# Memory attention: the softmax exponential and row sums on ScalarE, the key sums in the update matmul, and a new order around them

### Which function is being tuned?

```python
def step(carry, seg):
    mem, z = carry
    qq, kk, vv = seg
    sigma_q = jax.nn.elu(qq) + 1.0
    scores = jnp.einsum('bhsk,bhtk->bhst', qq, kk) / scale
    scores = jnp.where(causal_mask, scores, -jnp.inf)
    att_dot = jax.nn.softmax(scores, axis=-1) @ vv
    att_mem = sigma_q @ mem / (sigma_q @ z)
    sigma_k = jax.nn.elu(kk) + 1.0
    delta = vv - sigma_k @ mem / (sigma_k @ z)
    mem_new = mem + jnp.einsum('bhsk,bhsv->bhkv', sigma_k, delta)
    z_new = z + sigma_k.sum(axis=-2, keepdims=True).transpose(0, 1, 3, 2)
    att = beta * att_mem + (1.0 - beta) * att_dot
    out = att.reshape(Bsz, SEG, H * DV) @ Wo
    return ((mem_new, z_new), out)
```

### What does the change do?

The change touches only `phase_memory_attention`.

- Softmax: VectorE no longer subtracts the row maximum. ScalarE makes the negated, scaled maximum of the four 64-column rows (`neg_max`), and runs four exponentials of 64 columns each, with that as bias and with the row sum accumulated. VectorE's reduction for the row sum goes.
- Key sums: `neg_delta` has a 129th column that holds -1, so the update matmul also yields the sums of sigma of the keys, and VectorE's update adds all 129 columns of `memory`. `z_step`, its reduction and `step_sums` go.
- PSUM: `update_ps` and `out_ps` now begin at the same place in the two banks of `rows_ps`; before they had a half of each bank.
- Order: on PE the transposes of the probabilities come after the third projection unit. On DVE the first projection unit comes ahead of `att_part`. On POOL the values are weighed at the start of a pair, one pair later than before. The weights of the next group are split by ACT in the pair ahead of the switch pair, and by DVE one part there and two in the switch pair; before all were in the switch pair.

```diff
@@ -356,8 +355,8 @@
         proj_ps = m.ps("proj_ps", [P, 2, W])
         scores_y_ps = m.ps("scores_y_ps", [P, 2, D])
         scores_ps, y_ps = scores_y_ps[:, 0, :], scores_y_ps[:, 1, :]
-        rows_ps = m.ps("rows_ps", [P, 2, 2, COUPLES, DH])
-        update_ps, out_ps = rows_ps[:, :, 0], rows_ps[:, :, 1]
+        rows_ps = m.ps("rows_ps", [P, 2, 512])
+        update_ps, out_ps = (rows_ps[:, :, 0:COUPLES * n].rearrange("p x (i d) -> p x i d", d=n) for n in (DH + 1, DH))
         turn_ps = m.ps("turn_ps", [P, G, P])
         read_ps = m.ps("read_ps", [P, 2, 512])
 
@@ -416,6 +415,8 @@
                 self.c2 = b if ends else self.c + 2
                 self.first = kind == "first" and self.slot == 0
                 self.switch = kind == "switch" and b == 1
+                self.before_switch = kind == "switch" and b == 0 and p == 1
+                self.has_values_before = not (kind == "first" and self.slot == 0 or kind == "last" and self.slot == 3)
                 self.has_next_half = not (kind == "last" and b == 1)
                 self.has_second_next = kind != "last"
                 self.has_next_pair = not (kind == "last" and self.slot == 3)
@@ -541,6 +542,12 @@
                 weigh_values(0, 0, p)
 
             def pair(x):
+                probs_ready.wait_alone(pool, pool_passed, x.n)
+                if x.has_values_before:
+                    if x.switch and x.p == 1:
+                        beta_rest_loaded.wait(pool, x.g + 1)
+                    h, b, p = x.before
+                    weigh_values(h + 1, 1 - b, p)
                 if x.has_second_next:
                     if x.p == 0:
                         projected.wait_alone(pool, pool_passed, x.h)
@@ -551,10 +558,6 @@
                     beta_loaded.wait(pool, x.g)
                 pool.tensor_tensor(weighted_memory[:], from_memory[:], beta[:].unsqueeze(1).to_broadcast([P, 2, COUPLES, DH]),
                                    ALU.mult).then_inc(memory_weighted.sem, 1)
-                if x.has_next_half:
-                    if x.switch and x.p == 0:
-                        beta_rest_loaded.wait(pool, x.g + 1)
-                    weigh_values(x.h + 1, 1 - x.b, x.p)
 
             pairs(pool, pair)
 
@@ -710,14 +713,14 @@
                     turn_att(x.n - 1)
                 next_unit(1)
                 retrieve(x, ODD)
+                if x.slot == 0 and not x.first:
+                    project_out(x.q - 1, range(0, HEADS))
+                next_unit(2)
                 probs_ready.wait(pe, x.n)
                 att_lo_ready.wait_before(pe, x.n)
                 for i in range(COUPLES):
                     mm = pe.transpose(turn_ps[:, i, :], probs[:, i, :, :].rearrange("p b c -> p (b c)"), core.ident[:])
                 mm.then_inc(probs_turned.sem, 1)
-                if x.slot == 0 and not x.first:
-                    project_out(x.q - 1, range(0, HEADS))
-                next_unit(2)
                 update(x.n, ODD)
                 if x.has_next_pair:
                     turn_sigma(x.n + 1, x.next_h, x.next_b, 1 - x.p)
@@ -802,22 +805,25 @@
                     if x.has_next_half:
                         unit(x.h + 1, 1 - x.b, 3 * x.p + u)
 
-                if x.switch and x.p == 0:
-                    projected.wait(act, x.h)
-                    split_weights(x.g + 1, 0)
                 sigma_turned.wait(act, x.n)
                 act.activation(sigma_k[:].rearrange("p s i d -> p (s i d)"), turn_ps[:].rearrange("p a b -> p (a b)"),
                                ACT.Copy).then_inc(sigma_k_ready.sem, 1)
-                lowered.wait(act, x.n)
-                act.activation(probs[:], probs[:], ACT.Exp, scale=DH ** -0.5).then_inc(exps_ready.sem, 1)
-                if x.switch and x.p == 0:
-                    split_weights(x.g + 1, 1)
+                max_ready.wait(act, x.n)
+                act.activation(neg_max[:], row_max[:], ACT.Copy, scale=-DH ** -0.5).then_inc(neg_ready.sem, 1)
+                neg_ready.wait(act, x.n)
+                flat = probs[:].rearrange("p i b c -> p (i b) c")
+                for at in range(G):
+                    e = act.activation(flat[:, at, :], flat[:, at, :], ACT.Exp, bias=neg_max[:, at:at + 1], scale=DH ** -0.5,
+                                       accum_out=row_sum[:, at:at + 1])
+                e.then_inc(exps_ready.sem, 1)
                 next_unit(0)
+                if x.before_switch:
+                    split_weights(x.g + 1, 0)
                 if not x.first:
                     att_part(x.n - 1, x.quad_before, (x.slot - 1) % 4)
-                if x.switch and x.p == 0:
-                    split_weights(x.g + 1, 2)
                 next_unit(1)
+                if x.before_switch:
+                    split_weights(x.g + 1, 1)
                 probs_turned.wait(act, x.n)
                 act.activation(probs_t[:].rearrange("p i b c -> p (i b c)"), turn_ps[:, 0:COUPLES, :].rearrange("p a b -> p (a b)"),
                                ACT.Copy).then_inc(probs_t_ready.sem, 1)
@@ -825,6 +831,8 @@
                 if x.slot == 0 and not x.first:
                     copy_y(x.q - 1)
                 next_unit(2)
+                if x.before_switch:
+                    split_weights(x.g + 1, 2)
 
             pairs(act, pair)
             att_part(LAST_N, LAST_Q, 3)
@@ -861,8 +869,6 @@
                     last = dve.scalar_tensor_tensor(out=places[:, :, PLACE[0][seg], :], in0=by_head(x)[:, 0, :, seg], scalar=0.0,
                                                     in1=by_head(e)[:, 0, :, seg], op0=ALU.max, op1=ALU.add)
                 last.then_inc(sigma_ready.sem, 1)
-                sigma_ready.wait(dve, h, s + 1)
-                dve.reduce_sum(z_step[b][:, half], sigma_kt[b][:, half], AX_X).then_inc(z_ready.sem, 1)
 
             def retrieval(x, seg):
 
@@ -873,7 +879,7 @@
                     dve.reciprocal(inv_den[:], read_ps[:, :, DH:3 * (DH + 1):DH + 1]).then_inc(den_ready.sem, 1)
                 den_ready.wait(dve, x.n, seg + 1)
                 for i in range(COUPLES):
-                    last = dve.scalar_tensor_tensor(out=neg_delta[:, i, :], in0=read_of(key_read(i))[:, 0:DH],
+                    last = dve.scalar_tensor_tensor(out=neg_delta[:, i, 0:DH], in0=read_of(key_read(i))[:, 0:DH],
                                                     scalar=inv_den[:, 0, i:i + 1],
                                                     in1=v[x.b][:, x.p, seg, i, :], op0=ALU.mult, op1=ALU.subtract)
                 last.then_inc(delta_ready.sem, 1)
@@ -882,24 +888,16 @@
                 dve.memset(memory[:, :, :, 0:DH], 0.0)
                 return dve.memset(memory[:, :, :, DH], 1.0 / DH)
 
-            def step_sums(x, seg):
-                for a in range(2):
-                    z = memory[:, a, :, DH]
-                    dve.tensor_tensor(z, z, z_step[x.b][:, :, x.p, PLACE[a][seg]], ALU.add)
-
             def update(x, seg):
-                ends = seg == ODD and x.group_ends
-                if not ends:
-                    step_sums(x, seg)
                 updated.wait(dve, x.n, seg + 1)
-                if ends:
+                if seg == ODD and x.group_ends:
                     reset_memory().then_inc(memory_ready.sem, 1)
                 elif seg == EVEN:
-                    dve.tensor_tensor(memory[:, :, :, 0:DH], memory[:, :, :, 0:DH], update_ps, ALU.subtract).then_inc(memory_ready.sem, 1)
+                    dve.tensor_tensor(memory[:], memory[:], update_ps, ALU.subtract).then_inc(memory_ready.sem, 1)
                 else:
                     for half in range(2):
                         a = HOME[seg][half]
-                        last = dve.tensor_tensor(memory[:, a, :, 0:DH], memory[:, a, :, 0:DH], update_ps[:, half], ALU.subtract)
+                        last = dve.tensor_tensor(memory[:, a], memory[:, a], update_ps[:, half], ALU.subtract)
                     last.then_inc(memory_ready.sem, 1)
 
             def score_max(n):
@@ -911,17 +909,9 @@
                 masked.wait(dve, n)
                 dve.reduce_max(row_max[:], flat, AX_X).then_inc(max_ready.sem, 1)
 
-            def lower(n):
-                flat = probs[:].rearrange("p i b c -> p (i b) c")
-                max_ready.wait(dve, n)
-                dve.tensor_tensor(flat, flat, row_max[:].unsqueeze(2).to_broadcast([P, G, SEG]),
-                                  ALU.subtract).then_inc(lowered.sem, 1)
-
             def normalise(n):
                 flat = probs[:].rearrange("p i b c -> p (i b) c")
                 exps_ready.wait(dve, n)
-                dve.reduce_sum(row_sum[:], flat, AX_X).then_inc(sum_ready.sem, 1)
-                sum_ready.wait(dve, n)
                 dve.reciprocal(inv_sum[:], row_sum[:]).then_inc(inv_sum_ready.sem, 1)
                 inv_sum_ready.wait(dve, n)
                 dve.tensor_tensor(flat, flat, inv_sum[:].unsqueeze(2).to_broadcast([P, G, SEG]),
@@ -939,6 +929,7 @@
```

(32 more changed lines are left out.)

### Where does the old version spend its time?

How to read it: one execution, slowest core, us unless ns; L and a number is a source line. 1 busy time by engine, 2 the same in 40 slices (tenths; PEclk the granted TensorE clock), 3 DMA queues, 4 the chain that set the end, 5 groups by cost and what they waited for, 6 DMA issues and landing times. The chain is left out here.

```text
span 1856.9 us, 41232 instructions
## 1 busy us (share of the span) xinstructions
PE 1609.6 (87%) x14992; PEld 1197.6 (64%) x14992; DVE 1151.1 (62%) x2612; ACT 1007.7 (54%) x2124; POOL 525.1 (28%) x935
## 2 busy tenths in 40 slices
PE   2899988998989999998499984798899999959886
PEld 2788877887878878887377763343333333237776
DVE  5767767776766777776245533777868888023442
ACT  2655655565555666664244431167767888644332
POOL 2233323323323323321252320132251111133232
PEclk9899999999999989999699986589989999659998
DMA  6100001000100000000402116302110000000000
GB/s 216 44 5 4 4 11 39 5 3 10 42 6 4 3 10 5 5 3 4 158 1 91 68 69 222 128 8 70 53 35 1 2 2 2 1 9 1 12 12 23
DMA packets 47499, 64.63 MB, mean 35 GB/s; under 512 B 6208, under 2 KB 29152, under 8 KB 46816
## 3 DMA queue, kind: packets, MB, share of 16 engines
q1 hardware_dynamic: 39312, 50.67, 8.1%
q10 hardware_dynamic: 8016, 11.67, 2.1%
HBM read 41.08 MB, written 20.99 MB: 33 GB/s over the span
## 5 line engine op out<-in xcount | busy, mean ns | idle before, releaser
L1883 DVE TENSOR_REDUCE att_maxima<-att_rows_ps 128x2 f32<-128x1024 f32 (+3 forms) x320 | 334.4, 1065 | 102.9 <-PE att_rows_ps L1766 59.4
L1874 ACT ACTIVATE att_probs<-att_keyed_ps 128x512 f32<-128x512 f32 (+3 forms) x640 | 306.6, 532 | 115.4 <-PE att_keyed_ps L1781 102.4
L552 POOL TENSOR_TENSOR mem_weighted_memory<-mem_from_memory,mem_beta 128x512 f32<-128x512 f32 x64 | 81.7, 1277 | 493.8 <-ACT mem_from_memory L773 493.8
L1800 PE MATMUL att_out_ps<-att_probs,values_v_ones 128*32 128x256 f32 (+1 forms) x2304 | 199.1, 422 | 4.7 <-ACT att_out_t L1858 4.4
L1781 PE MATMUL att_keyed_ps<-stacks_q,stacks_k 50*128 50x512 f32 (+3 forms) x640 | 162.9, 506 | 21.0 <-ACT att_probs L1874 18.9
L1781 PEld LDWEIGHTS att_keyed_ps<-stacks_q,stacks_k 50*128 50x128 f32 x640 | 64.9, 200 | 161.2 <-ACT att_probs L1874 152.2
L1760 PE MATMUL att_rows_ps<-stacks_k,stacks_q 48*128 48x512 f32 (+3 forms) x640 | 136.5, 423 | 32.8 <-DMA stacks_k<-k_parts 21.9
L902 DVE TENSOR_TENSOR mem_memory<-mem_memory,mem_rows_ps 128x256 f32<-128x256 f32 x120 | 45.2, 419 | 104.2 <-PE mem_rows_ps L650 104.2
L533 POOL TENSOR_TENSOR mem_v_rest<-mem_v,mem_beta_rest 128x512 f32<-128x512 f32 x64 | 81.5, 1273 | 86.3 <-ACT mem_v L754 86.3
L650 PE MATMUL mem_rows_ps<-mem_neg_delta,mem_sigma_k 64*128 64x128 f32 x1024 | 93.1, 301 | 13.0 <-DVE mem_att L934 8.5
L1800 PEld LDWEIGHTS att_out_ps<-att_probs,values_v_ones 128*32 128x32 f32 x2304 | 48.6, 114 | 84.3 <-ACT att_probs L1874 44.6
(11 more groups left out here) (283 smaller groups left out, 4642.1 us busy)
## 6 DMA issues: line engine op xcount, KB each, us to landing
stacks_q<-q_parts ACTq DMA_DIRECT2D x32, 256.0 KB, 3.4
stacks_k<-k_parts SPq DMA_DIRECT2D x32, 256.0 KB, 10.4
q_parts<-front_parts SPq DMA_DIRECT2D x24, 256.0 KB
k_parts<-front_parts SPq DMA_DIRECT2D x24, 256.0 KB
in_x<-L_attn_x SPq DMA_DIRECT2D x4, 512.0 KB, 5.3
raw_k<-L_attn_Wk SPq DMA_DIRECT2D x4, 512.0 KB, 4.5
raw_q<-L_attn_Wq SPq DMA_DIRECT2D x4, 512.0 KB, 5.3
raw_v<-L_attn_Wv SPq DMA_DIRECT2D x4, 512.0 KB, 6.0
```

Of the source, the lines that this page charges most:

```text
L552: pool.tensor_tensor(weighted_memory[:], from_memory[:], beta[:].unsqueeze(1).to_broadcast([P, 2, COUPLES, DH]), ALU.mult).then_inc(memory ...
L1800: last = pe.matmul(out_ps[2 * HD * i:2 * HD * (i + 1), low:high], v_ones.weights(kb, side * PAIRS1 + 2 * g + hp), probs[:, s % 3, hp, side ...
L1874: act.activation(probs[:, s % 3, i // SIDES, i % SIDES, off:CHUNK], keyed_ps[:, (G * s + i) % 3, off:CHUNK], ACT.Exp, scale=HD ** -0.5).th ...
L1883: dve.reduce_max(maxima[:, :, hp, r, kc], rows_ps[:, place_of["rows", 2 * t + hp] % 2, :, 0:width], AX_X).then_inc(rows_read, 1)
```

### How long did it take before?

| | |
|---|---|
| time, median of 3 | 1871.94 us (1852.53 to 1873.18) |
| profiled execution, its own time | 1858.56 us |
| its span | 1856.9 us |
| PE busy | 1609.6 us (87%) |
| PEld busy | 1197.6 us (64%) |
| DVE busy | 1151.1 us (62%) |
| ACT busy | 1007.7 us (54%) |
| POOL busy | 525.1 us (28%) |
| mean granted TensorE clock | 0.916 |

### What did the forecast say?

TensorE was taken to bound the memory attention. Terms of -15 us at the switches, -10 us over the pairs and +3 us lost summed to -22 us, perhaps 3 us more from the clock: 1847 us, range 1822 to 1873 us.

### Did it help?

The kernel now needs 1.0% less time.

| | before | after |
|---|---|---|
| time, median of 4 | 1871.49 us (1852.53 to 1873.18) | 1836.78 us (1826.98 to 1849.61) |
| ratio after to before | | 0.990, 95% interval 0.9853 to 0.9948 |
| span of the profiled execution | 1856.9 us | 1836.2 us |
| mean granted TensorE clock in it | 0.916 | 0.928 |

The change makes the kernel about 1% faster. The ratio is taken over the undisturbed runs, so it lies nearer to 1 than the quotient of the medians.

What follows compares the result with a forecast made beforehand.

Steps and rivals of the forecast that it cites:

- a sum of -22 us: Whole kernel: -15 us at switches, -10 us over the pairs, +3 us lost; perhaps 3 us more from the clock.
- The switches, forecast at 15 us through earlier splits of the weights: At the three head-group switches: splitting the first weights one pair earlier saves 5 us each, 15 us in all.
- A saving of 10 us over all 64 pairs: Memory attention: less VectorE work brings deltas and mix forward, saving 0.15 us per pair, 10 us.
- Work taken from VectorE is mostly off the path: Steady pairs of memory attention: TensorE is busy 10.73 of 11.00 us, VectorE only 9.19, so little idle time is left.
- The later transposes, forecast to cost 3 us through ScalarE's copy of the probabilities: Each pair: that copy now falls close ahead of the next key transposes, losing 0.05 us per pair, 3 us.
- ScalarE's added work, forecast at 0.8 us per pair: Each pair: four short exponentials and a negation replace one exponential of about 0.4 us; ScalarE has over 3 us of room.

### Why was the prediction right, and where its steps missed?

The forecast was 1847 us (1822 to 1873), within 2% of before, by a sum of -22 us. Measured were 1836.78 us and a ratio of 0.990. Direction and range held. That the time came so near is in part luck: the stage gave 13.7 us where the sum said 22 us, several parts of that sum were mis-sized in both directions, and the clock of the later stages, whose code did not change, moves whole runs of one kernel by more than that (1836 to 1912 us in 26 runs of the kernel before).

In what follows, the stage is the memory attention with its 64 pairs of segments. Of the 63 distances between their row maxima, 15 hold an output projection, six belong to the three switches to the next group of heads (the pair ahead and the switch pair), one is the last, and 41 are ordinary.

**The main cause** is in the memory attention, which takes 13.7 us less (810.5 to 796.8 us from the first row maximum to the last). Three parts make it up, each shown by a kernel of its own. The new arithmetic alone (exponentials with their row sums on ScalarE, key sums in the update matmul), in the old order, shortens the stage by 18.4 us. The new orders of TensorE, VectorE and GpSimd on top of it lengthen it by 15.9 us, most of it through one copy on ScalarE that they delay. Splitting the weights of the next group a pair early then shortens it by 11.3 us. The rest of the difference between the two profiled executions, 7 us, came behind the stage, in unchanged code under another granted clock; that they belong to the change is not shown.

- **The switches, forecast at 15 us through earlier splits of the weights: near, they gave 17.8 us.** The cause was only half the one named. The early splits alone, in the kernel before, gave 9.5 us: the pair ahead of the switch grew by 2.3 us, since VectorE had 10.59 us of work in 11 us there and TensorE waited 1.6 us for it. The new arithmetic alone gave 7.5 us. The sum of the two, 17.0 us, is nearly all of the 17.8 us. Part of each is TensorE's clock, which no longer falls there: in the three switches it was 0.91, 0.91 and 0.73 before, and 1.00 after; with the new arithmetic alone one switch took 14.9 us at 1.00 and another 16.4 us at 0.90.
- **A saving of 10 us over all 64 pairs, because VectorE's deltas and mixed attention come earlier: the term was mis-sized.** The 41 ordinary pairs gave 1.2 us in the changed kernel, and 4.7 us with the arithmetic alone. The mechanism was right: TensorE's wait for the mixed attention fell from 7.4 to 1.9 us. Of those 7.4 us only 5.7 us lay outside the last two pairs; the forecast of 10 us went past this bound.
- **"Work taken from VectorE is mostly off the path": the step that failed.** It is nearly true of ordinary pairs, and of them alone. In the changed kernel with the key-sum and the row-sum reductions put back as dead work, 1.1 us per pair, the stage took 15.3 us more, nearly all at the pairs with an output projection and at the switches. TensorE there waited 10.1 us more for the low part of the attention. The mean busy share of VectorE (9.19 of 11 us in the kernel before) hid the places where its order stands ahead of something TensorE needs. With the two reductions put back and VectorE's old order, the stage lost as much (16.0 us), at other pairs. The subtraction that also went took 0.42 us where it ran alone and up to 1.35 us beside GpSimd's product of the values, 59.4 us in all; what its going brought by itself no kernel shows.
- **The later transposes, forecast to cost 3 us through ScalarE's copy of the probabilities: wrong place.** They delay another copy. ScalarE's program copies the output projection only after it has waited for the turned probabilities; TensorE's scores wait for that copy, 10.1 us in 15 waits, and those pairs grew by 8.4 us together. With this copy alone moved ahead of the wait, the stage took 13.1 us less than in the changed kernel.
- **ScalarE's added work, forecast at 0.8 us per pair: too low, harmless.** ScalarE's busy time grew by 1.1 us per pair. The four exponentials follow each other every 0.34 us, so that with the negation they take 1.7 us (407.61 to 409.29 us in one pair) in place of about 0.4 us. The forecast took the pace of four 128-column copies and left the accumulator reads out (187 ns each). ScalarE had the room: it is busy 8.50 of 11 us in an ordinary pair.
- **The last pairs, not in the forecast, gave 3.1 us.** They have no projection units to fill TensorE, so the chain through VectorE shows at once: the wait for the mixed attention fell from 1.76 to 0.95 us. The other 2.3 us are clock: behind that wait TensorE ran at half its clock in the kernel before (0.51 from 866.7 to 873.6 us) and at its full clock after.

The Trainium skill, "Perfetto Trace Analysis", section "Optimizing Scalar/DVE Operations", says that each ScalarE operation pays a cost of its own for reaching its data, and that grouping can help if the engine is saturated. The trace agrees on the cost: an exponential over 64 columns took 337 ns, the one over 256 columns before took 420 ns. ScalarE was not saturated here (8.50 of 11 us), and the ungrouped form did no harm that a run shows.

### What carries over to other kernels?

Taking work from a busy engine can pay even when it looks covered by another: look for the few pairs (a group's end, a projection, the last pass) in which its program order stands ahead of what the bounding engine needs. When a step is moved later on one engine, go through every in-order program that waits for it: what stands behind that wait moves too. Measure such a change by the distance between repeats of one instruction within the stage, and sort the distances by kind, since a whole run may be blurred by the clock of other stages. Then read the granted clock of each distance: where the bounding engine had idled, part of a loss or a gain is its clock.

### What did the runs show that was not expected?

- The same kernel before took 1836.18 us at a mean granted clock of 0.935 and 1911.69 us at 0.879, among 26 runs on one chip. In the profiled executions the memory attention has a mean clock of 0.98 to 1.00, and the low ones lie behind it. A gain of 14 us in one stage is therefore smaller than what the clock of the others does, and ratios of whole runs do not follow the stage in order: the changed kernel with the weight splits put back in the switch pair had a ratio of 1.0111 and a stage 2.5 us shorter than before, and the one with ScalarE's copy moved ahead had a stage 13.1 us shorter than the changed kernel and the same time. Why the later clock was low in the first was not settled.
- The fastest stage of those with the old order of TensorE, VectorE and GpSimd was that of the new arithmetic alone (792.1 us); with the early splits added to it, it was not run.
- An exponential with an accumulated sum shows as two ScalarE instructions, 337 ns and a read of 187 ns that overlap in part, 0.34 us from one pair of them to the next.
